# Normalising into a second tile and reloading half the partitions of x, with dummy matmuls, fewer f32 groups and new orders, in an eight-core convolution and feed-forward kernel

## The chip, the cores and the metric

The program runs on all 8 cores of one Trainium2 chip, each core on one image. The time is device microseconds of the slowest core, the median over several executions.

## What is computed

For each of 8 images x of 256 channels by 64 by 64:

```
x = x + conv3x3_mean(ln_c(x))      # ln_c: LayerNorm over the 256 channels of each pixel
t = tokens(x)                      # 4096 tokens of 256 features
n = ln_t(t)                        # LayerNorm over the 256 features
x_ge[p, 0:2]   = first index in 16 features of n that is > 0.5 (three fields of 16)
x_ge[p, 35:37] = n[65], n[66]      # at p = 0 and 1, the only positions that matter
y_add, y_sub   = three layers of 80 x 80 with relu between, weights Wa / Ws
y              = y_add, y_sub or x_ge by marks n[0], n[1], n[2] > 0.5
n[64:96] += 2 * one_hot(round(y[0, 50])), 2 * one_hot(round(y[1, 50])); n[80] += carry
out = t + n
```

## The kernel before

A core holds its image as 128 partitions by 32 slots by 256 channels: a partition is a column parity and an image row (rows of even columns in partitions 0 to 63, of odd ones in 64 to 127), a slot is a pair of columns. `xin` holds x once more for the convolution, 33 slots, the upper 64 partitions shifted by one slot, so that the 3 by 3 mean of a group of two slots is two banded matmuls, one on slots k and k+1, one on k+1 and k+2. `x1` holds x unshifted, and the result is built in it. So x is loaded twice in f32, into `xin` and into `x1`.

The stages, slot by slot:
- SyncE (lines 350 to 398) issues all DMAs in one order: loads of xin in six pieces (slots 0-1, 2-4, 5-8, 9-16, 17-24, 25-32), with bandf, weights and constants behind the third, band behind the fifth, and the five loads of x1 (slots 0-5, 6-13, 14-21, 22-27, 28-31, the chunks 0 to 4 of the second half) strewn in from the fourth on; then the ten stores.
- `x_statistics` (line 423, VectorE) takes mean and variance of two slots. `in_variance`, `in_root_inverse`, `in_quotient`, `in_deviation`, `in_gain`, `in_shift` (lines 454 to 487, VectorE, with a root by ScalarE at line 880, `in_root_of`) make a gain and a shift for each of five input chunks (slots 0-4, 5-8, 9-16, 17-24, 25-32).
- `norm` normalises one slot of xin in place. ScalarE's (line 891) does gain times x plus shift, that of VectorE and GpSimd (line 258) subtracts the mean and multiplies. A piece of two slots (the first of three) is ready when its norms are counted.
- `convolve` (line 1056, PE) makes 16 groups of two slots. Groups 0 to 8 are f32 matmuls on xin (line 1071). From group 9 on, slots are split in two f16 parts by `high` (ScalarE, line 897) and `low` (VectorE or GpSimd, line 272), and a group is four f16 matmuls (line 1076). There are four splits; of their `low`s, 0 and 1 are GpSimd's and 2 and 3 VectorE's. Two PSUM banks are used in turn: group g waits for the addition of group g-2.
- `add_convolution` (line 433, VectorE) adds a group to x1, `x1_statistics` (line 438) takes statistics. `out_variance` to `out_gain` (lines 489 to 526, root by ScalarE, `out_root_of`, line 886) give the second LayerNorm's gain and shift of a chunk; `marks`, `ranks`, `first_marks` (lines 531, 540, 546) find the first feature over the threshold.
- `operators` and `features` (lines 285 to 342, GpSimd) build 128 features for each token of a chunk: the first instruction is `ut` (line 295), the last two are the products into `feat` (line 338).
- `features_in` (PE transposes, line 1092), `features_out` (ScalarE, line 918), `layer1` (1107), `hidden1` (ScalarE, 927), `layer2` (1118), `layer2_rest` (1127), `hidden2` (934), `hidden2_rest` (941), `layer3` (1137 and 1142), each for one chunk, the middle ones for four quarters q of it. layer2 and layer3 are f32.
- `token_major` (VectorE transpose, 553) and `result` (VectorE for chunks 1, 2, 4 and GpSimd for 0 and 3) add the digits to x1; `scale_out` (two slots; ScalarE line 907, VectorE and GpSimd line 281) turns x1 into x1 + its LayerNorm. A chunk's upper half of channels is stored once scaled, the lower half after `result`.

The order of the work on each engine is a list written out by hand (VectorE lines 612 to 760, GpSimd 830 to 849, ScalarE 945 to 1049, PE 1149 to 1219, SyncE 387 to 397), and each engine runs its list strictly in order, so an instruction that waits holds up all behind it.

```
            awaited = list(range(N_OUT))
            for i, (lo, hi) in enumerate(LOADS):
                load_in(i)
...
                while awaited and i >= 2 and B_CHUNKS[awaited[0]][1] <= lo:
                    load_out(awaited.pop(0))
```

## Time and profile before

| | us |
|---|---|
| median of 3 runs (lowest, highest) | 85.96 (85.22, 86.05) |
| the profiled execution, its own time | 85.57 |
| its span on the slowest core (the cores: 81.9 to 83.8) | 83.8 |
| read from memory, written | 9.19 MB, 4.19 MB |

A span runs from the first instruction to the last of one core; the execution's own time has what lies around it too. In the rows PE is TensorE's matmuls and PEld its weight loads, DVE is VectorE, ACT ScalarE, POOL GpSimd, SP SyncE. The granted clock (PEclk) is a share of full speed. Durations of overlapping instructions in a row of the same kind are merged, and the ends of matmuls are modelled.

### The profile page before, as it was taken

How to read it: one execution, taken by the hardware profiler on the slowest of the kernel's cores; microseconds unless marked ns; L12 is line 12 of the kernel's file. 1: busy time of each engine (PE TensorE's matmuls, PEld its weight loads, DVE VectorE, ACT ScalarE, POOL GpSimd, SP SyncE). 2: the span in 40 equal slices, each digit the busy share in tenths (PEclk: the TensorE clock that was granted, in tenths of full speed). 3: DMA queues.
4: the chain of work that ended last, by engine and by line, in shares of the span. 5: the costliest groups of instructions: out<-in, count | busy, mean ns of one | idle time of the engine just before them, and what ended most of it. 6: DMA issues, size and time to landing. Idle time of an engine off the chain costs nothing.

```text
span 83.8 us, 1251 instructions; the slowest of 8 cores (81.9 to 83.8 us)
## 1 busy us (share of the span) xinstructions
PE 59.1 (71%) x316; PEld 27.2 (32%) x316; DVE 59.6 (71%) x185; ACT 57.3 (68%) x121; POOL 40.0 (48%) x116
## 2 busy tenths in 40 slices
PE   0000003999948779969988899969999999999200
PEld 0000002344413142434435343336542553666100
DVE  0116890874998899999996799997999919610650
ACT  6001129240099699999997999969899986897400
POOL 7200001130000288974799526957826888538800
PEclk9999999999999999999999999999999999999965
DMA  0998999999999983000600000000000089999185
GB/s 10 241 182 266 332 283 322 316 303 339 354 340 347 314 309 135 2 0 4 183 4 8 0 0 4 0 0 0 0 0 0 12 255 286 285 281 270 43 227 168
DMA packets 10518, 13.45 MB, mean 161 GB/s; under 512 B 400, under 2 KB 8976, under 8 KB 9872
## 3 DMA queue, kind: packets, MB, share of 16 engines
q1 hardware_dynamic: 10512, 13.39, 52.7%
q8 instruction: 2, 0.03, 0.1%
q14 instruction: 4, 0.03, 0.1%
HBM read 9.19 MB, written 4.19 MB: 160 GB/s over the span
## 4 chain that ended last, share of the span: by engine, by line
PE 34%; DVE 21%; POOL 13%; DMA 11%; ACT 8%; issue 6%; SPq 2%; POOLq 0%; DVEq 0%
DMA consts<-cst 11%; PE ps L1118 10%; PE ps L1071 7%; ACT xin L891 5%; POOL feat L338 4%; DVE out_stat L438 4%; PE ps L1142 4%; PE ps L1137 3%; DVE x L433 3%; DVE in_stat L423 3%; PE ps L1127 3%; PE ps L1107 3%; PE ps L1076 2%; DVE g L531 2%; DVE nlo L272 1%
## 5 line engine op out<-in xcount | busy, mean ns | idle before, releaser
L1071 PE MATMUL ps<-xin,bandf 128*128 128x512 f32 x36 | 19.1, 678 | 16.3 <-ACT xin L891 15.3
L1118 PE MATMUL ps<-h,wsb 128*128 128x384 f32 (+2 forms) x40 | 17.2, 527 | 0.0
L423 DVE BATCH_NORM_STATS2 in_stat<-xin 128x6 f32<-128x512 f32 x17 | 11.1, 695 | 8.0 <-DMA xin<-xoff 7.9
L891 ACT ACTIVATE xin<-xin,norm_shift,norm_gain 128x256 f32<-128x256 f32 x25 | 13.2, 591 | 5.1 <-DVE norm_shift L486 5.1
L1071 PEld LDWEIGHTS ps<-xin,bandf 128*128 128x128 f32 x36 | 7.4, 217 | 26.5 <-issue 23.5
L907 ACT ACTIVATE x<-x,shift,gain 128x256 f32<-128x256 f32 x24 | 13.1, 598 | 0.0
L433 DVE TENSOR_TENSOR x<-ps,x 128x512 f32<-128x512 f32 x16 | 10.8, 677 | 3.0 <-PE ps L1076 1.3
L934 ACT ACTIVATE h<-ps 128x384 f32<-128x384 f32 (+2 forms) x20 | 10.3, 513 | 1.6 <-PE ps L1118 1.2
L438 DVE BATCH_NORM_STATS2 out_stat<-x 128x6 f32<-128x512 f32 x16 | 10.8, 691 | 0.0
L927 ACT ACTIVATE h<-ps 128x384 f32<-128x384 f32 (+2 forms) x20 | 9.4, 506 | 0.2
L295 POOL TENSOR_TENSOR ut<-x,out_stat 128x12 f32<-128x12 f32 (+2 forms) x5 | 1.5, 291 | 16.6 <-DVE shift L525 16.6
L880 ACT ACTIVATE in_root<-in_stat,eps 128x8 f32<-128x8 f32 (+2 forms) x5 | 1.5, 298 | 9.7 <-DVE in_stat L423 9.7
L1118 PEld LDWEIGHTS ps<-h,wsb 128*128 128x128 f32 x40 | 6.6, 190 | 4.4 <-issue 3.9
L553 DVE STREAM_TRANSPOSE yt<-ps 128x192 f32<-128x192 f32 (+2 forms) x5 | 1.9, 389 | 6.9 <-PE ps L1142 6.9
L338 POOL TENSOR_TENSOR feat<-val,msk 128x198 bf16<-128x198 bf16 (+2 forms) x10 | 6.3, 658 | 0.4
L769 POOL TENSOR_TENSOR w_rest<-wsb,w 128x256 f32<-128x256 f32 x1 | 0.7, 669 | 11.6 <-ACT w L864 11.6
L1107 PE MATMUL ps<-featT,w 128*128 128x192 bf16 (+2 forms) x40 | 5.7, 253 | 0.5 <-ACT featT L918 0.3
L1076 PE MATMUL ps<-nhi,band 128*128 128x512 f16 x14 | 5.3, 379 | 0.9 <-DVE x L433 0.9
L1076 PE MATMUL ps<-nlo,band 128*128 128x512 f16 x14 | 5.3, 379 | 0.0
L1107 PEld LDWEIGHTS ps<-featT,w 128*128 128x128 bf16 x40 | 3.2, 97 | 6.0 <-issue 2.2
L918 ACT ACTIVATE featT<-ps 128x768 bf16<-128x768 bf16 (+2 forms) x5 | 4.2, 847 | 0.7 <-PE ps L1092 0.7
L1142 PE MATMUL ps<-h,wsb 128*32 128x192 f32 (+2 forms) x80 | 4.5, 343 | 0.0
(86 smaller groups left out, 101.3 us busy)
## 6 DMA issues: line engine op xcount, KB each, us to landing
xin<-xoff SPq DMA_DIRECT2D x3, 1024.0 KB, 15.7
x<-x SPq DMA_DIRECT2D x2, 1024.0 KB, 20.5
out<-x SPq DMA_DIRECT2D x4, 512.0 KB, 4.2
x<-x SPq DMA_DIRECT2D x2, 768.0 KB, 18.9
out<-x SPq DMA_DIRECT2D x4, 384.0 KB, 2.9
xin<-xoff SPq DMA_DIRECT2D x1, 512.0 KB, 6.9
x<-x SPq DMA_DIRECT2D x1, 512.0 KB, 24.8
out<-x SPq DMA_DIRECT2D x2, 256.0 KB, 2.4
```

The costliest lines, as they stand in the source:

```text
L338: ins = eng.tensor_tensor(by_part[:, :, 0:PARTS, m * NV:(m + 1) * NV], over(val[:, lo:hi, :].unsqueeze(2), shape), over(mask, shape), ALU. ...
L423: in_st.count(v.bn_stats(in_stat[:, j:j + 2, :].rearrange("p w n -> p (w n)"), xin[:, j:j + 2, :].rearrange("p w c -> p c w")))
L433: v.tensor_tensor(cols, ps[:, BANK_CONV + gr % 2, :].rearrange("p (w c) -> p w c", w=GROUP), cols, ALU.add).then_inc(x1_done, 1)
L438: out_st.count(v.bn_stats(out_stat[:, gr * GROUP:(gr + 1) * GROUP, :].rearrange("p w n -> p (w n)"), x1[:, gr * GROUP:(gr + 1) * GROUP, :] ...
L891: eng.activation(xin[:, j, :], xin[:, j, :], ACT.Identity, bias=norm_shift[:, j:j + 1], scale=norm_gain[:, j:j + 1]).then_inc(n_ready[piec ...
L907: ins = eng.activation(x1[:, k, :], x1[:, k, :], ACT.Identity, bias=shift[:, k:k + 1], scale=gain[:, k:k + 1])
L927: act.activation(h1[:, q, 0:width_of(b)], ps[:, BANK_L1 + q % 2, 0:width_of(b)], ACT.Relu).then_inc(h1_ready, 1)
L934: act.activation(h2[:, q, 0:width_of(b)], ps[:, BANK_L2 + q % 2, 0:width_of(b)], ACT.Relu).then_inc(h2_ready, 1)
L1071: ins = pe.matmul(bank, bandf[:, i, :], xin[:, k + i:k + i + GROUP, :], start=i == 0, stop=i == 1)
L1076: ins = pe.matmul(bank, band[:, i, :], src[:, k + i:k + i + GROUP, :], start=n == 0, stop=n == 3)
L1107: ins = pe.matmul(ps[:, BANK_L1 + q % 2, m * half:(m + 1) * half], w1[:, m, :], featT[:, at:at + half], start=True, stop=True)
L1118: pe.matmul(ps[:, BANK_L2 + q % 2, 0:width_of(b)], w2[:, 0:MAIN], h1[:, q, 0:width_of(b)], start=True, stop=True).then_inc(l2_done, 1)
```

## The change

Normalising writes a second tile `xn` in place of `xin`, so the raw slots stay. `x1` is now a view of the first 32 slots of xin. Its lower 64 partitions already hold what x1 needs; the upper 64, which are shifted by one slot, are loaded anew from an input of those 64 rows alone, chunk by chunk, each once all norms of its slots are done. The x loads of before are gone, weights, constants and band are loaded behind all of xin. `norm` of VectorE and GpSimd becomes gain times x plus shift, waiting for the shift. 28 bf16 matmuls on a cleared tile stand ahead of everything on PE, writing the bank of layer 3. Five groups are f32 instead of nine, and slots from 10 on are split in f16, in six splits. All hand-written orders are redone:

- VectorE clears `blank` first. Chunk 0's gain and shift come before the statistics of chunk 1, all four statistics of slots 9 to 16 and `in_variance(2)` come before `norm(v, 0)`, and the statistics of slots 17 to 32 and chunk 3's gain and shift before `add_convolution(0)`. It norms slots 1, 6, 0 (before 0, 1, 6, 8, 28, 32), does `low` 3, 4 and 5: 3 inside the small steps of chunk 1, 4 ahead of those of chunk 2 and 5 inside them; `scale_out` 12, 11 and 0 (before 13, 7, 11).
- GpSimd norms slots 4, 11, 14, 12, 15 first, then does weights_rest, low 1, weights_last, low 0, operators(0), features(0), low 2, operators(1), features(1), norm 32, and the rest as before; no scale_out.
- ScalarE: root 0, norm 3, root 1, norms 2, 5, 7, root 2, norms 13, 8, 10, 9, root 3, high 0, norm 16, weights_first, high 1, weights_second, root 4, norms 21, 20, 23, 24, 19, 17, 18, out root 0, norm 22, the constants, norms 26, 28, 27, 25, high 2, norm 30, scale_out 1, weights_third, high 3, features_out(0), out root 1, hidden1(0,0), high 4 and so on, with high 5 before features_out(1); scale_out 1, 3, 6, 2, 5, 9, 7, 4, 10, 8, 14, 13, 15.
- PE: conv 0 to 7, features_in(0), layer1 (0,0) and (0,1), conv 8, ..., conv 11 ahead of features_in(1), layer3(0) and conv 12 behind it; conv 13 and 14 between layers of chunk 1, conv 14 before features_in(2) and layer2(1,3) and conv 15 behind it.

```diff
--- before
+++ after
+WARM = 28
-F32_GROUPS = 9
-SPLITS = ((18, 21), (21, 25), (25, 29), (29, 33))
+F32_GROUPS = 5
+SPLITS = ((10, 13), (13, 17), (17, 21), (21, 25), (25, 29), (29, 33))
...
         xin = sb("xin", [P, IN_SLOTS, C], F32)
+        xn = sb("xn", [P, IN_SLOTS, C], F32)
-        x1 = sb("x1", [P, SLOTS, C], F32)
+        x1 = xin[:, 0:SLOTS, :]
+        blank = sb("blank", [P, 512], BF16)
...
         def norm(eng, j):
-            eng.wait_ge(in_gain_ready, chunk_of(j) + 1)
-            eng.tensor_scalar(xin[:, j, :], xin[:, j, :], in_stat[:, j, 1:2], norm_gain[:, j:j + 1], ALU.subtract,
-                              ALU.mult).then_inc(n_ready[piece_of(j)], 1)
+            eng.wait_ge(norm_ready, chunk_of(j) + 1)
+            eng.tensor_scalar(xn[:, j, :], xin[:, j, :], norm_gain[:, j:j + 1], norm_shift[:, j:j + 1], ALU.mult,
+                              ALU.add).then_inc(n_ready[piece_of(j)], 1)
...
         @block.sync
-            def load_out(b):
+            def reload(b):
                 lo, hi = B_CHUNKS[b]
-                sp.dma_start(x1[:, lo:hi, :], x_d[:, lo:hi, :]).then_inc(x1_loaded[b], 16)
+                for p in range(piece_of(lo), piece_of(hi - 1) + 1):
+                    wait_normalised(sp, p)
+                sp.dma_start(x1[H:P, lo:hi, :], x_d[:, lo:hi, :]).then_inc(x1_loaded[b], 16)
+            for i in range(len(LOADS)):
                 load_in(i)
-                if i == 2:
+                if i == 1:
                     sp.dma_start(bandf[:, :, :], bandf_d).then_inc(bandf_loaded, 16)
-                    sp.dma_start(weights[:, :], weights_d).then_inc(w_loaded, 16)
-                    sp.dma_start(cst[:, :], cst_d).then_inc(cst_loaded, 16)
-                if i == 4:
-                    sp.dma_start(band[:, :, :], band_d).then_inc(band_loaded, 16)
-                while awaited and i >= 2 and B_CHUNKS[awaited[0]][1] <= lo:
-                    load_out(awaited.pop(0))
-            for b in awaited:
-                load_out(b)
+            sp.dma_start(weights[:, :], weights_d).then_inc(w_loaded, 16)
+            sp.dma_start(cst[:, :], cst_d).then_inc(cst_loaded, 16)
+            sp.dma_start(band[:, :, :], band_d).then_inc(band_loaded, 16)
...
+            reload(0)
+            reload(1)
+            reload(2)
+            reload(3)
+            reload(4)
+            store_upper(1)
             store_upper(0)
-            store_upper(3)
-            store_upper(1)
             store_upper(2)
             store_lower(1)
             store_lower(2)
+            store_upper(3)
             store_lower(0)
...
         @block.vector
             x_statistics(0, 0)
             x_statistics(0, 2)
             x_statistics(0, 3)
-            x_statistics(1, 5)
-            x_statistics(1, 7)
             in_root_inverse(0)
             in_variance(0)
             in_quotient(0)
             in_deviation(0)
+            in_gain(0)
+            x_statistics(1, 5)
+            in_shift(0)
+            x_statistics(1, 7)
+            norm(v, 1)
+            in_root_inverse(1)
             in_variance(1)
-            in_gain(0)
-            in_root_inverse(1)
-            in_shift(0)
             in_quotient(1)
             in_deviation(1)
-            norm(v, 0)
             in_gain(1)
-            norm(v, 1)
             in_shift(1)
             norm(v, 6)
-            norm(v, 8)
-            x_statistics(2, 9)
+            x_statistics(2, 15)
             x_statistics(2, 13)
             x_statistics(2, 11)
-            x_statistics(2, 15)
+            x_statistics(2, 9)
+            in_variance(2)
+            norm(v, 0)
+            in_root_inverse(2)
+            in_quotient(2)
+            x_statistics(3, 21)
+            in_deviation(2)
+            in_gain(2)
+            in_shift(2)
+            x_statistics(3, 19)
+            x_statistics(3, 17)
+            x_statistics(3, 23)
+            x_statistics(4, 27)
+            in_root_inverse(3)
+            in_variance(3)
+            in_quotient(3)
+            x_statistics(4, 29)
+            in_deviation(3)
+            x_statistics(4, 31)
+            in_gain(3)
+            x_statistics(4, 25)
+            in_shift(3)
             add_convolution(0)
-            in_variance(2)
-            in_root_inverse(2)
             add_convolution(1)
-            in_quotient(2)
             x1_statistics(0)
-            in_deviation(2)
+            in_root_inverse(4)
             x1_statistics(1)
-            in_gain(2)
             add_convolution(2)
-            in_shift(2)
-            x_statistics(3, 23)
-            x_statistics(3, 21)
             x1_statistics(2)
-            x_statistics(3, 17)
-            x_statistics(3, 19)
+            in_variance(4)
+            in_quotient(4)
+            out_variance(0)
+            out_root_inverse(0)
+            in_deviation(4)
+            out_quotient(0)
+            in_gain(4)
+            out_deviation(0)
+            in_shift(4)
+            out_threshold(0)
+            marks(0)
+            out_gain(0)
+            ranks(0)
             add_convolution(3)
-            out_root_inverse(0)
-            out_variance(0)
-            in_variance(3)
-            in_root_inverse(3)
-            out_quotient(0)
-            in_quotient(3)
-            out_deviation(0)
-            in_deviation(3)
-            out_threshold(0)
-            in_gain(3)
-            out_gain(0)
-            in_shift(3)
-            marks(0)
+            first_marks(0)
             add_convolution(4)
             x1_statistics(3)
-            ranks(0)
             add_convolution(5)
-            first_marks(0)
             x1_statistics(4)
             add_convolution(6)
-            x_statistics(4, 31)
             x1_statistics(5)
             x1_statistics(6)
-            x_statistics(4, 27)
-            x_statistics(4, 29)
-            x_statistics(4, 25)
             add_convolution(7)
             out_root_inverse(1)
             out_variance(1)
-            in_variance(4)
             out_quotient(1)
-            in_root_inverse(4)
             out_deviation(1)
-            in_quotient(4)
+            low(v, 3)
             out_threshold(1)
             marks(1)
             out_gain(1)
             ranks(1)
-            in_deviation(4)
+            x1_statistics(7)
             add_convolution(8)
-            in_gain(4)
             first_marks(1)
-            in_shift(4)
+            x1_statistics(8)
             add_convolution(9)
-            x1_statistics(7)
-            x1_statistics(8)
             add_convolution(10)
             x1_statistics(9)
-            norm(v, 28)
             x1_statistics(10)
-            add_convolution(11)
-            norm(v, 32)
+            low(v, 4)
             out_variance(2)
             out_root_inverse(2)
+            add_convolution(11)
             out_quotient(2)
-            low(v, 2)
             out_deviation(2)
+            low(v, 5)
             out_threshold(2)
             marks(2)
             out_gain(2)
+            ranks(2)
+            add_convolution(12)
+            add_convolution(13)
             token_major(0)
-            add_convolution(12)
-            ranks(2)
+            first_marks(2)
             x1_statistics(11)
-            first_marks(2)
-            add_convolution(13)
             x1_statistics(12)
             x1_statistics(13)
...
         @block.gpsimd
+            norm(pool, 4)
+            norm(pool, 11)
+            norm(pool, 14)
+            norm(pool, 12)
+            norm(pool, 15)
             weights_rest()
+            low(pool, 1)
             weights_last()
+            low(pool, 0)
             operators(pool, fc, 0)
             features(pool, fc, 0)
-            low(pool, 0)
-            low(pool, 1)
+            low(pool, 2)
             operators(pool, fc, 1)
             features(pool, fc, 1)
-            scale_out(pool, 4)
-            norm(pool, 25)
-            norm(pool, 29)
+            norm(pool, 32)
...
         @block.scalar
             in_root_of(0)
+            norm(act, 3)
             in_root_of(1)
-            convert_constants()
-            norm(act, 4)
-            norm(act, 3)
             norm(act, 2)
-            weights_first()
+            norm(act, 5)
             norm(act, 7)
-            norm(act, 5)
             in_root_of(2)
-            weights_second()
-            norm(act, 12)
+            norm(act, 13)
+            norm(act, 8)
             norm(act, 10)
             norm(act, 9)
-            norm(act, 15)
-            norm(act, 13)
+            in_root_of(3)
+            high(act, 0)
+            norm(act, 16)
+            weights_first()
+            high(act, 1)
+            weights_second()
+            in_root_of(4)
+            norm(act, 21)
+            norm(act, 20)
+            norm(act, 23)
+            norm(act, 24)
+            norm(act, 19)
+            norm(act, 17)
+            norm(act, 18)
+            out_root_of(0)
+            norm(act, 22)
+            convert_constants()
+            norm(act, 26)
+            norm(act, 28)
+            norm(act, 27)
+            norm(act, 25)
+            high(act, 2)
+            norm(act, 30)
+            scale_out(act, 1)
             weights_third()
-            out_root_of(0)
-            norm(act, 11)
-            in_root_of(3)
-            norm(act, 14)
-            norm(act, 16)
-            norm(act, 24)
-            norm(act, 21)
-            norm(act, 17)
-            norm(act, 19)
-            norm(act, 18)
-            norm(act, 20)
-            high(act, 0)
-            norm(act, 22)
-            norm(act, 23)
-            high(act, 1)
+            high(act, 3)
             features_out(0)
             out_root_of(1)
-            scale_out(act, 0)
-            in_root_of(4)
             hidden1(0, 0)
...
         @block.tensor
+            pe.wait_ge(blank_set, 1)
+            for _ in range(WARM):
+                pe.matmul(ps[:, BANK_Y, :], blank[:, 0:P], blank[:, :], start=True, stop=True)
...
                 if gr < F32_GROUPS:
                     for i in range(2):
-                        ins = pe.matmul(bank, bandf[:, i, :], xin[:, k + i:k + i + GROUP, :], start=i == 0, stop=i == 1)
+                        ins = pe.matmul(bank, bandf[:, i, :], xn[:, k + i:k + i + GROUP, :], start=i == 0, stop=i == 1)
```

## Rows read from the trace of the kernel before

**Rows 1.** Page, part 1: busy time, share of the span, instructions

```profile
PE 59.1 (71%) x316; PEld 27.2 (32%) x316; DVE 59.6 (71%) x185; ACT 57.3 (68%) x121; POOL 40.0 (48%) x116
```

**Rows 2.** Stretches: length; PE, PEld, DVE, ACT, POOL busy; PEclk; DMA share; GB/s

```profile
14.98:49.50 34.52, 30.25 (x119) 12.99 (x118) 30.75 (x88) 26.29 (x56) 16.11 (x37) 1.00 0.53 177
15.00:28.00 13.00, 11.68 (x23) 4.72 (x22) 10.70 (x29) 6.15 (x15) 0.67 (x1) 1.00 1.00 336
28.60:38.50 9.90, 7.98 (x31) 3.58 (x30) 9.88 (x26) 9.64 (x20) 7.71 (x17) 1.00 0.34 117
55.60:78.10 22.50, 22.44 (x178) 12.08 (x178) 14.27 (x52) 19.66 (x43) 14.58 (x53) 1.00 0.45 129
```

**Rows 3.** Timeline, VectorE's statistics and a norm: start, duration, what

```profile
8.52 1.30 DVE L423 BATCH_NORM_STATS2 in_stat<-xin 128x6 f32<-128x512 f32 x2 [0.61 <-DMA xin<-xoff]
...
11.05 0.41 DVE L258 TENSOR_SCALAR xin<-xin,in_stat,norm_gain 128x256 f32<-128x256 f32 x1
...
14.98 2.50 DVE L423 BATCH_NORM_STATS2 in_stat<-xin 128x6 f32<-128x512 f32 x4 [2.41 <-DMA xin<-xoff]
```

**Rows 4.** Waits: who waited for whom, us in total, times, longest

```profile
PE ps L1071 <- ACT xin L891: 15.3, 3, 14.0
```

**Rows 5.** Timeline, hand-over of chunks 1 and 2 and what stands beside

```profile
38.88 0.27 POOL L295 TENSOR_TENSOR ut<-x,out_stat 128x16 f32<-128x16 f32 x1 [1.65 <-DVE shift L525]
...
42.25 1.23 POOL L338 TENSOR_TENSOR feat<-val,msk 128x264 bf16<-128x264 bf16 x2
...
49.58 0.23 POOL L295 TENSOR_TENSOR ut<-x,out_stat 128x16 f32<-128x16 f32 x1 [2.35 <-DVE shift L525]
...
53.24 2.29 POOL L338 TENSOR_TENSOR feat<-val,msk 128x264 bf16<-128x264 bf16 x2
...
53.82 1.21 DVE L272 TENSOR_TENSOR nlo<-xin,nhi 128x1024 f16<-128x1024 f32 x1
...
55.59 0.62 PE L1092 MATMUL ps<-identb,feat 128*128 128x128 bf16 x8 [0.67 <-POOL feat L338]
```

**Rows 6.** Timeline, PE's pace: weight loads of f32, a gap, f16 matmuls

```profile
17.57 0.34 PEld L1071 LDWEIGHTS ps<-xin,bandf 128*128 128x128 f32 x1 [0.52 <-issue]
...
18.43 0.34 PEld L1071 LDWEIGHTS ps<-xin,bandf 128*128 128x128 f32 x1 [0.52 <-issue]
19.12 0.19 PEld L1071 LDWEIGHTS ps<-xin,bandf 128*128 128x128 f32 x1 [0.36 <-issue]
19.55 0.19 PEld L1071 LDWEIGHTS ps<-xin,bandf 128*128 128x128 f32 x1 [0.24 <-issue]
...
24.63 1.98 PE L1071 MATMUL ps<-xin,bandf 128*128 128x512 f32 x4 [1.06 <-ACT xin L891]
...
37.26 0.38 PE L1076 MATMUL ps<-nlo,band 128*128 128x512 f16 x1
37.48 0.38 PE L1076 MATMUL ps<-nhi,band 128*128 128x512 f16 x1
```

**Rows 7.** Groups by line: GpSimd's two forms of tensor_scalar

```profile
L281 POOL TENSOR_SCALAR x<-x,gain,shift 128x256 f32<-128x256 f32 x2 | 1.2, 610 | 0.0
L258 POOL TENSOR_SCALAR xin<-xin,in_stat,norm_gain 128x256 f32<-128x256 f32 x2 | 2.6, 1288 | 0.0
```

**Rows 8.** ScalarE's timeline: five norms, a high, hiddens, a scale_out

```profile
23.00 2.57 ACT L891 ACTIVATE xin<-xin,norm_shift,norm_gain 128x256 f32<-128x256 f32 x5 [4.43 <-DVE norm_shift L486]
...
45.91 1.06 ACT L897 ACTIVATE nhi<-xin 128x1024 f16<-128x1024 f32 x1 [0.51 <-POOL xin L258]
46.88 1.07 ACT L927 ACTIVATE h<-ps 128x512 f32<-128x512 f32 x2
...
47.83 1.08 ACT L907 ACTIVATE x<-x,shift,gain 128x256 f32<-128x256 f32 x2
```

126 lines of the change are left out of this document (62 added, 64 removed).

## The prediction

> **What bounds the kernel now.** I read the times of the cores first: the profiled run took 85.57 us, its slowest core spans 83.8 us, so 1.77 us lie outside. Then the engines' shares: PE and VectorE are 71% busy, ScalarE 68% [rows 1]. No single engine is the bound over the whole span, so the table of stretches matters [rows 2]. VectorE works 30.75 us of the 34.52 between 14.98 and 49.50, and from 28.6 to 38.5 it hardly ever stops (9.88 of 9.90). From 55.6 to 78.1 PE takes over (22.44 of 22.50). Before 14.98 VectorE waits for loads; the landings show as the starts of the statistics that wait for them, slots 5 to 8 at 8.52 and slots 9 to 16 at 14.98, the DMA's share being 1.00 in 15 to 28 [rows 2, 3]. Of 15.3 us in which PE waits for ScalarE's norms, 14.0 stand before its first convolution [rows 4]. The first `ut` of a chunk on GpSimd, released by `out_gain`, shows when VectorE has handed it over: chunk 1 at 38.88, chunk 2 at 49.58; chunk 2's features end at 55.53, PE takes them at 55.59 [rows 5], and from there PE alone sets the end. So the path is: loads, then VectorE's list, then GpSimd's features of chunk 2, then a dense PE.
>
> **The loads.** A slot of all 128 partitions is 0.131 MB. Up to and with slots 9 to 16 the queue now holds 17 slots, bandf, weights and constants: 2.23+0.13+0.38+0.10 = 2.84 MB. After the change weights and constants stand behind all of xin, which leaves 2.36 MB. Between the landings at 8.52 (1.18 MB) and 14.98 (2.84 MB) the rate was 257 GB/s, in the full stretch 15 to 28 it was 336 [rows 2, 3]. From 8.52 on the missing 1.18 MB take 4.6 or 3.5 us: landing between 12.0 and 13.1, and I take 12.9, since small rows of weights and constants were part of the slow rate but not all. Gain 2.1 us. At 312 GB/s (between the two rates, nearer to the full stretch) 16 more slots land at 16.3 and 19.6, weights at 20.8, constants and band at 21.4.
>
> **PE's beginning.** 28 bf16 matmuls of 512 columns are added on an idle PE. At full pace a 512-column f16 matmul moves on every 0.22 us, and an f32 one shows as two records 0.43 apart; the first f32 records were 0.86 apart until 18.43 [rows 6]. The column of the granted clock says 1.00 there, but the spacing is that of the 1.2 GHz level, after 14 us without work, and that of 2.4 GHz from 19.12 on. The dummies can start once VectorE has cleared `blank`, near 1.2. Ten at the doubled 0.43 and 18 at 0.22 end near 9.5. The first convolution needs slots 0, 1, 2; `norm(v, 0)` now stands behind four statistics of slots 9 to 16 (four in 2.50 [rows 3]), so it ends at 12.9+2.5+0.15+0.4 = 16.0, not 11.5. PE sits idle for 6.5 us between, and I count its first two convolutions at half pace as before, 6.1 us: 16.0 to 22.1. That costs nothing, as VectorE comes to `add_convolution(0)` only at 22.8: behind the statistics of slots 17 to 32 (eight more, 4.9 us) and two chains of small steps. With the dummies' warmth kept, the two would end at 19.4, which also gains nothing. Bound of the dummies: 0 either way.
>
> **VectorE's list up to the hand-over of chunk 2.** Busy now 30.75 us from 14.98 to 49.50 [rows 2]. Norms of 28 and 32 leave (2 x 0.4 [rows 3]), norm 0 comes in (0.4); of the three lows 3, 4 and 5 (1.2 each [rows 5]) only one stood ahead of this point: +2.4. Everything else (statistics, eleven of the additions, the small steps) is the same: 32.75 us. Waits, by walking the two lists: 0.55 for the last load (19.0 to 19.6); one at `out_root_inverse(0)`; one at `out_root_inverse(1)`. For the first, ScalarE from `in_shift(2)` at 17.4 does four norms at 0.52 [rows 8] and a root (19.8), high 0 (0.84), norm 16, weights_first (weights landed at 20.8), high 1 (1.06), weights_second (0.8), a root, seven norms (3.6), and is at `out_root_of(0)` near 27.3 to 27.6, where VectorE wants it near 26.8: 0.8. For the second, ScalarE does seven norms, high 2, high 3, a scale_out and features_out first and comes at 35.9 against 35.2: 0.7. Together with small gaps 2.4 in place of 3.77. The hand-over comes at 12.9+32.75+2.4 = 48.05, against 49.50: 1.4 us gained.
>
> Two costs inside this. GpSimd gets norms 11, 14, 12, 15, in the form multiply/add with gain and shift; norms of GpSimd today are subtract/multiply and cost 1.29 each, its scale_out of the same size, multiply/add, 0.61 [rows 7]. I take 0.61, that form's; at 1.29 high 0 and so ScalarE and the root come 1.3 us later. And `reload(0)` waits for norm 0 (16.0), queues behind band (21.4) and moves 0.39 MB to 64 partitions. At the 310 GB/s of now it lands at 22.7, at half of that, 24.0; the walk needs it at 22.8, and the wait at the root behind it hides 0.8. So 0 to 0.5; I take 0.2. The later reloads have slack: reload(1) is issued near 19.5 and needed at 29, reload(2) near 28 for 34, reload(4) after GpSimd's norm 32 near 44 for 55. Nothing but stores stands behind them on SP, the first of which is not ready before.
>
> The Trainium skill, "SBUF — State Buffer", section "Door 1: The DMA port swizzle", says that a transfer to one half of the partitions reaches only 8 of 16 ports, 196 against 328 GB/s measured. By that reload(0) takes 2.0 us, lands at 23.4, and the sum below stays within its 0.2. No row of before shows such a transfer.
>
> **GpSimd and PE behind the hand-over.** From `ut` to the end of features(2) now 5.95 us (49.58 to 55.53), of which the two feat products are 2.29; chunk 1's, of the same size, took 1.23. Beside the slow pair VectorE ran low 3 (tensor_tensor, 1.21) [rows 5]; after the change low 5 is over before the hand-over. I count 1.2, with 2.3 as the other end. Features of chunk 2 end at 48.1+4.9 = 53.0 rather than 55.53: 2.5 ahead. PE until then: conversion of groups 5 to 8 to f16 takes 4 x 0.87 = 3.5 us off it (four f32 records at 0.43 against four f16 at 0.22 each [rows 6]), and it has idle time anyway, so only its order counts; conv 14 leaves the dense part and layer2(1,3) of the same 0.86 enters. But ScalarE does not keep pace: it has six highs instead of four (+1.9) and a scale_out group more (+1.1). From `out_root_of(1)` at 36.0 it has 4 hidden1 of 384, 4 hidden2, 2 highs, 2 norms, 6 scale_outs, features_out(1), hidden2_rest, 7 hidden of 512 and 2 roots: 19 us without a gap (a hidden of 512 0.54, one of 384 0.44, a high or a scale_out group 1.06 [rows 8], a features_out 1.0, a norm 0.52), so `features_out(2)` begins at 55.0 against 56.24 and its last hidden2 of chunk 1 ends near 57. PE's layer3(1) ends at 58.5 against 60.24: 1.7 ahead. Behind it PE has the same dense 18 us and the same tail (VectorE's result(4), last store). Scale-outs and stores are reordered: upper half 3 goes out seventh, with group 13 on ScalarE near 74; 1.7 MB stored behind it at some 280 GB/s end with the last result, worth 0 to 0.5; I take 0.1.
>
> **Sum.** 85.57 - 1.7 + 0.1 = 84.0 for an execution like the profiled one (span 82.2). The median of the runs shown is 0.39 above that run, so 84.4.
>
> **Rivals.**
> (a) PE stays at half pace in the thin stretch: slower. Between its second convolution (22.1) and the release of the third (add 0, 23.4), and again while it waits for add 2 and add 3, PE has gaps of 1.3 to 1.5 us. If these leave it at 1.2 GHz, f32 convolutions 2, 3 and 4 take 3.4 us each and f16 ones 1.7: the third ends at 26.8, the fifth at 33.6, the eighth at 38.7, so add 7 comes at 38.7 instead of 34.7: +4.0, part of it (some 1 us) caught up where PE has slack. 84.4+3.0 = 87.4. It decides above 1.6 us of delay. Against it: today a gap of 1.06 us before 24.63 leaves the pace full (four records in 1.98 us [rows 6]), and PE is 81% busy in 28.6 to 38.5 [rows 2], about what it would be then. For it: the gaps are longer and follow more closely. The Trainium skill, "TensorE: Matmul & The Clock Gate", section "HAM oscillation — how this bites in real kernels", has the clock fall again at waits between bursts; by that the 28 dummies, 6.5 us ahead of the first convolution, are lost too. Rows of before show only the cold start.
> (b) The loads and weights come late or GpSimd's norms cost 1.29: ScalarE reaches `out_root_of(0)` 1.3 to 1.6 us later and the whole gain is used up: 84.4+1.3 = 85.7, no change.
> (c) The feat pair at 1.2 and loads at 336 GB/s (12.0): 0.9 more at the loads, most of it passed on where ScalarE follows: 83.4.
>
> **Chances.** Forecast 84.4 with its own surroundings (83.7 to 85.0): 0.40; (c) 0.12; (b) 0.24; (a), with stalls of the redone orders that have the same effect, 0.24. A measurement of this kernel tells about 1% from no change, so the borders are 85.1 and 86.8. Faster: 0.40+0.12 = 0.52; same 0.24; slower 0.24. Range for 8 in 10: 82.7 (c with nothing lost) to 87.0 (most of (a)); the likeliest alone 83.7 to 85.0.
>
> **What would show it.** Slots 9 to 16's statistics at 12.9; first f32 convolution at 16.0, at 0.86 spacing; first addition near 22.8 on a released reload; GpSimd norms at 0.61; `out_root` of chunk 0 near 27.4; `ut` of chunk 2 near 48.1; feat pair of chunk 2 at 1.2; PE's features_in(2) near 53, and PE dense until 76.4. Wrong if PE shows 0.86 spacing after 23, if norm 0 is early, if reload(0) lands after 24, or if VectorE has over 3 us of waits between 20 and 48.

## The result and the profile after

The changed kernel is slower, by 1.2% in one measurement and 2.2% in another, where I had forecast 84.4 us and faster.

| | before | after |
|---|---|---|
| median (lowest to highest) of 4 runs each, us | 85.78 (85.22 to 86.05) | 87.11 (86.45 to 88.19) |
| ratio, 95% interval | | 1.0124 (1.0065 to 1.0184) |
| ratio when the same kernel ran again | | 1.0221 (1.0169 to 1.0272) |
| span of a core, mean over all executions, us | 82.8 | 83.3; 82.8 again |
| span of an execution's slowest core, mean, us | 83.5 to 83.7 | 85.2; 85.0 again |

Ratios leave out executions in a slow state (one die over 1% longer than the other at a lower clock, or a time over 1.5% above the fastest of the same kernel), while medians and mean spans hold all, and since the spread described below can by itself put an execution there, a ratio flatters a kernel that has it.

The profile below is of the second measurement of the changed kernel (`after_again`). In the profile of the first, one core spanned 86.2 us: its last load of `xin` was there at 21.3 (20.7 at the latest on the others), its first addition came at 26.0, and then it lost PE's pace in the way described below. Why its loads were late stays open.

The last two lines of the table are the finding: the mean core has moved by 0.5 us at most, the slowest by 1.5 to 1.6, and the time is that of the slowest. The list of the cores of the changed kernel, with the mean granted clock of each:

```profile
core 0: 81.8 us, clock 0.927
core 1: 84.8 us, clock 0.905
core 2: 83.5 us, clock 0.925
core 3: 81.5 us, clock 0.952
core 4: 82.4 us, clock 0.954
core 5: 83.5 us, clock 0.930
core 6: 84.5 us, clock 0.906
core 7: 82.1 us, clock 0.950
```

Four cores are at 81.5 to 82.4, four at 83.5 to 84.8. The kernel before had two groups too, which the range in my table didn't show: cores 2, 4 and 5 at 81.9 to 82.3, the others at 83.3 to 83.8, and I had worked on core 3, the slowest.

What parts the two groups after the change stands in their timelines. First core 0, of the four shorter spans (start, duration, engine, line, what, idle time before it and who ended it):

```profile
16.14 6.61 PE L1087 MATMUL ps<-xn,bandf 128*128 128x512 f32 x8 [6.88 <-DVE xn L263]
...
23.41 1.29 DVE L440 TENSOR_TENSOR xin<-ps,xin 128x512 f32<-128x512 f32 x2 [0.90 <-DMA xin<-xup]
...
24.25 5.39 PE L1087 MATMUL ps<-xn,bandf 128*128 128x512 f32 x12 [1.49 <-DVE xin L440]
...
26.24 0.69 DVE L440 TENSOR_TENSOR xin<-ps,xin 128x512 f32<-128x512 f32 x1 [0.25 <-PE ps L1087]
...
29.73 0.26 POOL L300 TENSOR_TENSOR ut<-xin,out_stat 128x12 f32<-128x12 f32 x1 [2.52 <-DVE shift L532]
...
48.58 0.27 POOL L300 TENSOR_TENSOR ut<-xin,out_stat 128x16 f32<-128x16 f32 x1 [3.55 <-DVE shift L532]
```

And core 1, of the four longer spans, with four of its f32 weight loads:

```profile
16.08 6.04 PE L1087 MATMUL ps<-xn,bandf 128*128 128x512 f32 x8 [5.73 <-DVE xn L263]
...
24.58 1.29 DVE L440 TENSOR_TENSOR xin<-ps,xin 128x512 f32<-128x512 f32 x2 [1.29 <-DMA xin<-xup]
...
25.42 8.21 PE L1087 MATMUL ps<-xn,bandf 128*128 128x512 f32 x12 [3.30 <-DVE xin L440]
...
29.21 0.69 DVE L440 TENSOR_TENSOR xin<-ps,xin 128x512 f32<-128x512 f32 x1 [2.06 <-PE ps L1087]
...
29.82 0.34 PEld L1087 LDWEIGHTS ps<-xn,bandf 128*128 128x128 f32 x1 [0.52 <-issue]
30.67 0.34 PEld L1087 LDWEIGHTS ps<-xn,bandf 128*128 128x128 f32 x1 [0.52 <-issue]
31.32 0.19 PEld L1087 LDWEIGHTS ps<-xn,bandf 128*128 128x128 f32 x1 [0.31 <-issue]
31.75 0.19 PEld L1087 LDWEIGHTS ps<-xn,bandf 128*128 128x128 f32 x1 [0.24 <-issue]
...
32.68 0.26 POOL L300 TENSOR_TENSOR ut<-xin,out_stat 128x12 f32<-128x12 f32 x1 [5.00 <-DVE shift L532]
...
51.53 0.27 POOL L300 TENSOR_TENSOR ut<-xin,out_stat 128x16 f32<-128x16 f32 x1 [3.55 <-DVE shift L532]
```

Both cores begin PE's first convolution at 16.1. On core 1 the first addition then waits 1.29 us for `reload(0)` and PE stands idle for 3.30 us. Its twelve f32 matmuls of convolutions 2 to 4 take 8.21 us, not 5.39: the weight loads come 0.86 apart until 31.32 and 0.43 after, the two paces of [rows 6], 1.2 and 2.4 GHz. VectorE waits 2.06 us for the third addition instead of 0.25 (0.75 to 2.06 on the four slow cores, 0.25 or 0.26 on the others), chunk 0 is handed over at 32.68 rather than 29.73, chunk 2 at 51.53 rather than 48.58, and the core ends 3.0 us later. The difference of 2.95 is complete at chunk 0 and nothing behind it gives any back: 1.17 of it is the later first addition (24.58 against 23.41), 1.8 the longer wait at the third. The same stretch in both cores (PE, PEld, DVE, ACT, POOL busy, granted clock, DMA share, GB/s), core 0 first:

```profile
25.00:34.00 9.00, 7.64 (x23) 2.67 (x21) 8.60 (x28) 8.41 (x19) 5.85 (x18) 1.00 0.45 101
```

```profile
25.00:34.00 9.00, 8.58 (x14) 3.51 (x15) 6.80 (x25) 5.98 (x15) 3.77 (x9) 0.66 0.08 19
```

At a clock of 0.66 PE is busier (8.58 against 7.64) and gets through fewer instructions (14 against 23); VectorE and ScalarE lose 1.8 and 2.4 us of work.

The page of this execution (core 1), against [rows 1]: every engine has more busy time, PE by 7.6 us, with 9.2 us of dummies in its first 10.4; its granted clock in slices of 2.1 us is below.

```profile
PE 66.7 (79%) x344; PEld 30.6 (36%) x344; DVE 60.6 (71%) x184; ACT 59.6 (70%) x124; POOL 41.4 (49%) x119
...
PEclk9999998555975569999999999999999999999995
```

### The profile page after: what moved, and what is told of

It reads as the page before. It is cut to its first block, busy times and chain, and to the rows that moved or that the text cites. A ratio compares the mean times of both kernels' runs of the same rounds, so it can differ in the third digit from the quotient of the medians.

```text
span 86.2 us, 1324 instructions; the slowest of 8 cores (81.8 to 86.2 us)
## 1 busy us (share of the span) xinstructions
PE 66.0 (77%) x344; PEld 30.4 (35%) x344; DVE 60.6 (70%) x184; ACT 59.7 (69%) x124; POOL 41.4 (48%) x119
## 4 chain that ended last, share of the span: by engine, by line
PE 38%; DMA 24%; DVE 12%; ACT 10%; POOL 7%; issue 4%; SPq 2%; ACTq 0%; POOLq 0%
PE ps L1134 14%; DMA xin<-xoff 12%; DMA xin<-xup 12%; PE ps L1087 4%; PE ps L1158 4%; PE ps L1123 4%; PE ps L1143 4%; PE ps L1153 3%; PE ps L1092 3%; DVE in_stat L430 3%; ACT nhi L906 3%; ACT xn L900 3%; ACT featT L927 2%; POOL xn L263 2%; DVE xin L440 2%
## 5 line engine op out<-in xcount | busy, mean ns | idle before, releaser
L1087 PE MATMUL ps<-xn,bandf 128*128 128x512 f32 x20 | 14.6, 905 | 11.0 <-DVE xn L263 6.8
L900 ACT ACTIVATE xn<-xin,norm_shift,norm_gain 128x256 f32<-128x256 f32 x24 | 12.9, 590 | 5.5 <-DVE norm_shift L493 5.5
L916 ACT ACTIVATE xin<-xin,shift,gain 128x256 f32<-128x256 f32 x26 | 14.2, 605 | 0.0
L440 DVE TENSOR_TENSOR xin<-ps,xin 128x512 f32<-128x512 f32 x16 | 10.6, 676 | 3.6 <-PE ps L1087 2.1
L1087 PEld LDWEIGHTS ps<-xn,bandf 128*128 128x128 f32 x20 | 5.7, 297 | 19.6 <-issue 19.6
L263 POOL TENSOR_SCALAR xn<-xin,norm_gain,norm_shift 128x256 f32<-128x256 f32 x6 | 4.4, 746 | 14.2 <-DVE norm_shift L493 14.2
L445 DVE BATCH_NORM_STATS2 out_stat<-xin 128x6 f32<-128x512 f32 x16 | 10.6, 688 | 0.0
L1067 PE MATMUL ps<-blank 128*128 128x512 bf16 x28 | 8.0, 456 | 1.2 <-DVE blank L414 1.2
L906 ACT ACTIVATE nhi<-xn 128x1024 f16<-128x1024 f32 (+1 forms) x6 | 6.1, 1012 | 1.2 <-POOL xn L263 1.2
L277 POOL TENSOR_TENSOR nlo<-xn,nhi 128x1024 f16<-128x1024 f32 (+1 forms) x3 | 5.9, 1966 | 0.4 <-ACT nhi L906 0.4
```

What stands on the lines that cost most here:

```text
L440: v.tensor_tensor(cols, ps[:, BANK_CONV + gr % 2, :].rearrange("p (w c) -> p w c", w=GROUP), cols, ALU.add).then_inc(x1_done, 1)
L445: out_st.count(v.bn_stats(out_stat[:, gr * GROUP:(gr + 1) * GROUP, :].rearrange("p w n -> p (w n)"), x1[:, gr * GROUP:(gr + 1) * GROUP, :] ...
L900: eng.activation(xn[:, j, :], xin[:, j, :], ACT.Identity, bias=norm_shift[:, j:j + 1], scale=norm_gain[:, j:j + 1]).then_inc(n_ready[piece ...
L906: eng.activation(nhi[:, lo - SPLIT_LO:hi - SPLIT_LO, :], xn[:, lo:hi, :], ACT.Copy).then_inc(hi_ready[i], 1)
L916: ins = eng.activation(x1[:, k, :], x1[:, k, :], ACT.Identity, bias=shift[:, k:k + 1], scale=gain[:, k:k + 1])
L1087: ins = pe.matmul(bank, bandf[:, i, :], xn[:, k + i:k + i + GROUP, :], start=i == 0, stop=i == 1)
```

## The experiments

None leaves out any of the computation, and each is timed against the kernel before. "Cores" gives the mean span of a core and that of the slowest core over all executions.

### 1. The dummies away

```diff
-WARM = 28
+WARM = 0
```

> The 28 dummy matmuls ahead of PE's work are left out, nothing else. In the changed kernel's profile they end at 9.1 us, PE idles 5.7 to 8.2 us, and the first eight f32 records take 5.8 to 6.7 us on all eight cores. Theory A (the dummies are lost in the gap, and cost nothing): first eight records 6.1 to 6.7 us, every core's hand-over of chunk 2 as before this edit, time 87.1 within 1%. Theory B (the dummies do harm, since the clock's fall after them lands on the convolutions that VectorE waits for): without them the granted clock stays 1.00 in the profile as in the kernel before, convolutions 2 to 4 go at full pace on all cores, and the slowest core's span falls to 84, time about 85.5.

Median 87.11, ratio 1.0216 (1.0158 to 1.0274); cores 83.1 and 84.8. The time is that of the change. The first eight f32 records took 5.1 to 6.6 us, against 5.3 to 6.6 behind the dummies: what 28 matmuls that end at 8.7 to 10.4 give is gone at 16. Five cores had 7.0 to 7.1 us in convolutions 2 to 4, so theory B fell too.

### 2. PE's gap filled with 8, then with 16 matmuls

```diff
             convolve(1)
+            for _ in range(8):
+                pe.matmul(ps[:, BANK_Y, :], blank[:, 0:P], blank[:, :], start=True, stop=True)
             convolve(2)
```

> Eight more dummy matmuls on the cleared tile stand between convolution 1 and convolution 2 (1.7 us at full pace). Theory C (two of eight cores lose 1.5 to 2 us because PE idles 2.4 to 4.3 us after convolution 1 and goes on at half pace): no core shows convolutions 2 to 4 in more than 5.5 us, no VectorE wait over 0.5 us for the third addition, the slowest core loses 1.5 to 2 us of span, time 85.5 to 86. Rival D (it is the late loads that cost, whatever the clock): the slowest core keeps waits of 1.5 us or more for the reload and of 2 to 3 us for the weights, and the time stays at 87 within 0.5.

Median 85.85, ratio 1.0019 (0.9975 to 1.0062); cores 82.5 and 83.9. Eight cheap matmuls (1.89 us) give nearly all of the loss back. Three cores of the profiled execution still ran at half pace. One of them, core 7, and then core 4, which stayed at 5.39 behind a gap hardly shorter than the 2.22 and 2.27 us that lost it on cores 2 and 6:

```profile
20.73 1.89 PE L1168 MATMUL ps<-blank 128*128 128x512 bf16 x8
...
25.37 7.08 PE L1087 MATMUL ps<-xn,bandf 128*128 128x512 f32 x12 [2.75 <-DVE xin L440]
```

```profile
25.32 5.39 PE L1087 MATMUL ps<-xn,bandf 128*128 128x512 f32 x12 [2.13 <-DVE xin L440]
```

With 16 in place of 8 in the same lines:

> Sixteen dummies between convolutions 1 and 2 instead of eight. With eight, three of eight profiled cores still went at half pace after idle gaps of 2.1 to 2.7 us. Theory C (the gap ahead of convolution 2 decides): all eight cores show 12 f32 records of convolutions 2 to 4 in 5.4 us, no wait over 0.6 us for the third addition, and the time is 0.3 to 0.8 us under that with eight (85.1 to 85.6). Rival F: where the reload is there early the sixteen dummies themselves (3.5 us) hold convolution 2 up, VectorE waits 0.5 to 1.2 us on the cores that were undisturbed, and the time is no better than with eight (85.9).

Median 85.46, ratio 1.0002 (0.9972 to 1.0032); cores 82.7 and 83.6. All eight cores took 5.31 to 5.39 us for convolutions 2 to 4, and the slowest core came 1.5 us sooner than after the change. Yet the third addition now waited 0.3 to 2.25 us, since the fill itself holds convolution 2 up where it is not needed. So the pace is shown to be most of the loss, and this fill repays about what it costs.

### 3. Weights' conversion moved behind the norms

```diff
-            weights_first()
             high(act, 1)
-            weights_second()
             in_root_of(4)
...
             out_root_of(0)
+            weights_first()
             norm(act, 22)
             convert_constants()
+            weights_second()
...
-            weights_rest()
             low(pool, 1)
-            weights_last()
             low(pool, 0)
+            weights_rest()
+            weights_last()
```

> ScalarE's weights_first and weights_second and GpSimd's weights_rest and weights_last are moved behind the second root of chunk 0, so that nothing of the front waits for the weights' load. In the changed kernel ScalarE stood 0 to 3.4 us (3.4 on the slowest core) at that load, with high 1, the root of chunk 4 and seven norms behind it. Theory D (late loads cost through the in-order list of ScalarE): the slowest core's hand-over of chunk 2 comes 1 us or more earlier, time 86. Theory C (only PE's pace costs): the wait of VectorE moves from the root to the reload or to convolution 2, the hand-over of the slowest core moves by under 0.5, time 87.

Median 88.03, ratio 1.0308 (1.0234 to 1.0382); cores 84.3 and 86.0: worse. From the third addition to `ut` of chunk 0 it took 4.33 us, not 3.48. `ut` did not wait for GpSimd's conversions but for VectorE's small steps, and two of these, which now ran beside the conversions, took 0.54 and 0.64 us instead of 0.17 each. Core 0 (0.54 to 0.55 and 0.63 to 0.64 on all eight):

```profile
31.55 0.67 POOL L774 TENSOR_TENSOR w_rest<-wsb,w 128x256 f32<-128x256 f32 x1 [5.47 <-ACT w L873]
31.70 0.54 DVE L517 TENSOR_TENSOR out_sd<-out_quotient,out_root 128x6 f32<-128x6 f32 x1
...
32.74 0.81 POOL L779 TENSOR_TENSOR w_last<-w_rest,w_second 128x256 f32<-128x256 f32 x1 [0.53 <-ACT w_second L878]
32.95 0.64 DVE L531 TENSOR_SCALAR gain<-rstd 128x6 f32<-128x6 f32 x1
...
33.73 0.21 POOL L300 TENSOR_TENSOR ut<-xin,out_stat 128x12 f32<-128x12 f32 x1 [0.18 <-DVE shift L532]
```

What waiting for the weights costs ScalarE is not settled by this.

### 4. Norm 0 ahead of the statistics of slots 9 to 16

```diff
             norm(v, 1)
+            norm(v, 0)
...
             in_variance(2)
-            norm(v, 0)
```

> norm(v, 0) is put right behind norm(v, 1), ahead of the chain of chunk 1. PE's first convolution then starts near 11.5 instead of 16, 2.4 us behind the dummies, and reload(0) is issued at 11.5 instead of 15.8. Theory D (the reload is late because it is issued late): it lands at 22.5 or earlier on all cores, the waits of 0.7 to 1.6 us at the first addition vanish, time 86. Theory E (it is late because it stands behind all other loads in the queue, and these end late): it lands as before, 22.8 to 26. Theory C: the first two convolutions run at full pace (3.5 us), end near 15, PE then idles 8 us until the first addition, and convolutions 2 to 4 start at half pace on all eight cores: each core waits 1.5 to 2 us at the third addition, time 88.

Median 86.60, ratio 1.0165 (1.0078 to 1.0253); cores 83.7 and 84.7; in the profile the spread is nearly gone, on the slow side (83.2 to 84.2). Core 1:

```profile
10.92 3.67 PE L1087 MATMUL ps<-xn,bandf 128*128 128x512 f32 x8 [1.07 <-ACT xn L900]
...
24.09 8.36 PE L1087 MATMUL ps<-xn,bandf 128*128 128x512 f32 x12 [9.50 <-DVE xin L440]
```

This kernel shows the pace twice. Where the first eight records come 1.03 to 1.78 us behind the dummies (four cores), they are at full pace, 3.67 us; where they come 2.37 to 2.69 us behind (the other four), they take 5.16 to 5.37. Then PE idles for 7 to 9.5 us, and the next twelve take 6.85 to 8.36 on all eight cores; seven wait 2.06 for the third addition and one 1.73. And `reload(0)`, issued at 12.3 to 13.2 instead of 15.3 to 16.1, was there only some 0.5 us sooner in the mean of the cores (first additions at 23.0 to 24.3 instead of 23.1 to 24.6): they still waited 0.94 to 1.44 us. So it is hardly norm 0 that holds it.

### 5. Reload of all 128 partitions

```diff
-                sp.dma_start(x1[H:P, lo:hi, :], x_d[:, lo:hi, :]).then_inc(x1_loaded[b], 16)
+                sp.dma_start(x1[:, lo:hi, :], x_d[:, lo:hi, :]).then_inc(x1_loaded[b], 16)
```

> The changed kernel with reloads of all 128 partitions (the lower half rewrites what is there), so twice the bytes. Reload(0) of 64 partitions landed 7.1 to 10.1 us after its issue near 16, the later ones of 0.52 MB in 5.3 to 6.3. Theory P (a load to half the partitions goes at half rate, so the bytes double for nothing): landings within 0.6 us of those, first additions wait 0.8 to 2 as before, time 87.1 within 0.7. Theory Q (the rate is that of all ports either way): reload(0) lands 1.2 us later, the first additions wait 2 to 3, time 88 or more.

Ratio 0.9842 (0.9762 to 0.9923), but from two of four executions (83.59 and 84.48; the other two took 86.17 and 86.75); median of all 85.33, cores 82.0 and 83.2. Twice the bytes of reload, and the median is 2% under the change's 86.95 and 87.11, which neither theory had. That it also beats the kernel before (85.47) is not shown by four executions. The reloads land 0.3 to 1.0 us later: median us from issue to landing, core 2, the change first, then this kernel.

```profile
xin<-xup SPq DMA_DIRECT2D x2, 512.0 KB, 5.4
xin<-xup SPq DMA_DIRECT2D x2, 384.0 KB, 6.3
```

```profile
xin<-x SPq DMA_DIRECT2D x2, 1024.0 KB, 6.4
xin<-x SPq DMA_DIRECT2D x2, 768.0 KB, 6.6
```

A stretch of each in which only reloads run (DMA share and GB/s are the last two columns), in the same order:

```profile
31.50:33.50 2.00, 1.99 (x9) 0.55 (x8) 2.00 (x4) 2.00 (x4) 1.62 (x10) 1.00 0.91 221
```

```profile
30.00:33.00 3.00, 2.82 (x12) 0.83 (x10) 3.00 (x6) 2.98 (x6) 2.59 (x11) 1.00 1.00 307
```

221 GB/s at a share of 0.91 against 307 at 1.00: half of the partitions go at 0.72 of the rate, so that half of the bytes take some 70% of the time. The rule of the Trainium skill that I had weighed ("SBUF — State Buffer", "Door 1: The DMA port swizzle", 196 against 328 GB/s) agrees in kind. But `reload(0)` of 128 partitions made the first addition wait 0 to 0.81 us, less than the 0.9 to 1.6 of the half one, and the first additions came at 23.3 in the mean of the cores instead of 23.9. In this profile (86.17 us) two cores still went at half pace, behind gaps of 2.63 and 4.05 us, and spanned 83.5 and 84.2; the other six 81.3 to 82.7. That halving the load saves little is shown; why the full one is better for the first addition is not.

### 6. All repairs of the beginning at once

Norm 0 early as in 4, `reload(0)` ahead of weights and constants on SP, 26 matmuls in PE's gap, and ScalarE's and GpSimd's weight conversions spread between norms and lows.

```diff
+            reload(0)
             sp.dma_start(weights[:, :], weights_d).then_inc(w_loaded, 16)
...
             norm(act, 20)
+            weights_first()
             norm(act, 23)
             norm(act, 24)
+            weights_second()
```

> The changed kernel with norm 0 early, reload(0) queued directly behind xin and ahead of weights, constants and band, the weights' conversion moved back by three norms on ScalarE and interleaved on GpSimd, and 26 dummies between convolutions 1 and 2. Theory E (the reload's place in the queue sets its landing): it lands 1 to 1.5 us earlier than with norm 0 early alone (21.5 to 22), VectorE's waits at the first addition fall from 0.9-1.4 to under 0.3, the hand-over of chunk 0 comes at 28 to 28.5 on an undisturbed core, slowest core 82.5, time 84.5. Rival R (the loads' end itself is late on some core, and the root of chunk 0 behind the weights takes the place of the wait): hand-over of chunk 0 no earlier than 29.2, time 85.5 to 86.

Median 87.09, ratio 1.0179 (1.0126 to 1.0232); cores 84.1 and 85.2. A miss. The reload's wait went, so its place in the queue does set its landing. But the last load of `xin` took its place: VectorE waited 0.6 to 1.6 us for it on all eight cores (in experiment 4 on one, 0.26), and the first additions came at 23.7 to 24.9. And the 26 matmuls ended 2.5 to 5.4 us before the gap did on seven cores, whose next twelve records took 7.1 to 8.3 us; on the eighth 0.93 us were left, and they took 5.39. Core 5:

```profile
14.59 5.78 PE L1168 MATMUL ps<-blank 128*128 128x512 bf16 x26
25.73 7.53 PE L1087 MATMUL ps<-xn,bandf 128*128 128x512 f32 x12 [5.37 <-DVE xin L440]
```

### 7. The kernel before with dummies, 44 and 28

```diff
+            pe.wait_ge(blank_set, 1)
+            for _ in range(44):
+                pe.matmul(ps[:, BANK_Y, :], blank[:, 0:P], blank[:, :], start=True, stop=True)
```

Nothing else of the change is in it, but the tile that is cleared for them.

> The kernel before with one part of the change alone: 44 dummies on PE ahead of the first convolution, sized to end near 12.9 at full pace, its first convolution starting at 12.7 to 14.0. Theory G (the cold start sets the slowest core of the kernel before, through VectorE's waits of 0.9 to 1.5 us for the second addition on five of eight cores, and 0 to 0.5 on the others): the first 16 f32 records take 7 us instead of 8.6 to 10, the wait for the second addition vanishes, all cores' spans fall to 81 to 82.3, time 84.2 (ratio 0.985). Rival H (that wait only hides another, as the x load or the root): spans of the slow cores fall by under 0.5, ratio within 1%.

Median 84.08, ratio 0.9855 (0.9812 to 0.9898); cores 81.9 and 82.4. This beats both kernels, and no core waits for the second addition any more. Core 7:

```profile
10.64 2.75 PE L1059 MATMUL ps<-blank 128*128 128x512 bf16 x12
13.38 3.67 PE L1078 MATMUL ps<-xin,bandf 128*128 128x512 f32 x8
...
18.66 3.67 PE L1078 MATMUL ps<-xin,bandf 128*128 128x512 f32 x8 [1.62 <-DVE x L436]
```

With 28, the number of the change:

> The kernel before with the change's own 28 dummies alone, which end near 9.1, some 4 us ahead of its first convolution at 12.7 to 14; with 44, which end near 12.5, all its convolutions went at full pace and the ratio was 0.9855. If the distance to the real work decides (theory C): the first 16 f32 records take 8.6 to 10 us again on half of the cores or more, ratio 0.995 to 1.003. Rival T (any early activity is enough): 7.2 to 7.6 us on all cores, ratio 0.985.

Median 85.38, ratio 1.0016 (0.9984 to 1.0048); cores 82.8 and 83.6. Core 3:

```profile
1.18 8.27 PE L1059 MATMUL ps<-blank 128*128 128x512 bf16 x28 [1.18 <-DVE blank L410]
12.94 10.12 PE L1078 MATMUL ps<-xin,bandf 128*128 128x512 f32 x16 [3.50 <-ACT xin L894]
```

Dummies that run up to the first convolution save 1.4%; ones that end 2.8 to 4.8 us ahead of it save nothing, the sixteen records taking 8.75 to 10.12 us on all cores. The wait that the 44 end is VectorE's for the second addition, which in the kernel before was 0.45 to 1.5 us on cores 0, 1, 3, 5, 6 and 7 and none on cores 2 and 4.

### 8. The change again, and both repairs with and without the first dummies

> The changed kernel as it is, beside the others of this call. Its single executions so far had a mean over all cores of 83.3 us of span and a mean slowest core of 85.2, against 82.8 and 83.6 of the kernel before. Theory C plus P (late reload everywhere, half pace on some cores): the same again, two to five of eight cores with convolutions 2 to 4 in 6.9 us or more, time 87.1, ratio 1.012 to 1.02. Rival S (the first measurement was an unlucky chip): ratio within 1% of 1.

Median 86.95, ratio 1.0221 (1.0169 to 1.0272); its profile is the one above: four of eight cores at half pace (6.89, 7.08, 8.21, 8.39 us), and exactly these have the four long spans.

The edits of 5 and the 8 matmuls of 2 together:

> The changed kernel with reloads of all 128 partitions and eight dummies between convolutions 1 and 2, both repairs at once. Alone the first gave a mean core of 82.0 and a slowest of 83.2, the second 82.5 and 83.9. If the two losses are separate (theory C plus P): no core with half pace in convolutions 2 to 4 or one at most, mean core 81.6, slowest 82.3, time 84.3, ratio 0.985. If they are one loss seen twice (an early reload shortens PE's gap as well): as reload_128 alone, time 84.5 to 85.3.

Median 84.60 beside 85.26 for the kernel before, ratio 0.9882 (0.9844 to 0.9921); cores 81.7 and 82.7. One core of the profile is at half pace (core 3, gap 2.40, records 7.08, span 83.9). The same with `WARM = 0`:

> As r128_fill8 without the 28 dummies at the start. Theory A (the first dummies do nothing, being 5.7 to 8.2 us ahead of the first convolution): same time as r128_fill8 within 0.3, first eight records 5.1 to 6.6 us in both. Rival (they keep the clock's windows in step, or help the later recovery): slower by 0.5 or more.

Median 85.26, ratio 0.9983 (0.9944 to 1.0022); cores 82.0 and 83.3.

| mean of the slowest core, us | no fill | 8 matmuls |
|---|---|---|
| reload of 64 partitions | 85.0 to 85.2 | 83.9 |
| reload of 128 partitions | 83.2 | 82.7 |

Each repair alone takes 1.1 to 2.0 us off the slowest core, both together 2.3 to 2.5, where their sum would be 2.9 to 3.3. That would fit two repairs of one gap, but with 4 to 12 executions of each kernel, on several chips, it is not shown. The missing first dummies cost 0.7 us in the last pair and nothing in the first experiment; the timelines of the pair show no wait that differs by it, and it stays open.

## Why the prediction was wrong

**The step that failed.** The sum had PE at full pace in convolutions 2 to 4 on every core, with nothing for the pace (it stood in rival (a), behind a gap of 1.3 us), and 0.2 for the wait for `reload(0)`. In the profile above the gap before convolution 2 is 2.8 to 3.7 us on seven of eight cores, `reload(0)` is waited for 0.85 to 1.58 us, and on four cores the twelve records take 6.9 to 8.4 us instead of 5.4. VectorE's list shows what that costs. From the statistics of slots 9 to 16 to the hand-over of chunk 2 the sum had 32.75 us of work and 2.4 of waits. Core 0, then core 1 (length; PE, PEld, DVE, ACT, POOL busy; PEclk; DMA share; GB/s):

```profile
12.98:48.58 35.60, 27.83 (x118) 12.14 (x118) 33.47 (x90) 29.57 (x61) 18.61 (x41) 0.87 0.43 115
```

```profile
12.91:51.53 38.62, 30.06 (x118) 13.06 (x118) 33.38 (x89) 29.06 (x60) 18.59 (x40) 0.82 0.40 107
```

The work is 0.6 to 0.7 over the sum on both, the waits are 2.1 on core 0 and 5.2 on core 1. Two of the signs that I had named for being wrong are there: spacing of 0.86 after 23, and a `reload(0)` that lands after 24 (on four cores).

**The base of the sum.** I took 1.7 us off the profiled execution, whose slowest core is core 3. Its span of 83.8 and its hand-over at 49.58 [rows 5] hold a wait of 1.17 us for the cold second convolution (PE's first sixteen records 9.54 us). Core 4 of the same execution had no such wait, handed chunk 2 over at 47.68 and ended at 81.9. Core 3, then core 4:

```profile
20.18 0.69 DVE L433 TENSOR_TENSOR x<-ps,x 128x512 f32<-128x512 f32 x1 [1.17 <-PE ps L1071]
```

```profile
47.68 0.23 POOL L295 TENSOR_TENSOR ut<-x,out_stat 128x16 f32<-128x16 f32 x1 [2.35 <-DVE shift L525]
```

The changed kernel's quick cores hand over at 48.3 to 49.2 (forecast 48.1) and end at 81.5 to 82.4 (forecast 82.2). So the walk through the queues was near, and this base alone would not have spoilt the forecast of the time: with all eight cores at 82.4 or less, and the 2.1 us that lie outside the span here, it would have been 84.5. But it hid what the gain is. Cores 2, 4 and 5 of the kernel before end at 82.1 in the mean, the four quick ones after at 82.0: a core that hardly waited for the cold second convolution (0.45 us on core 5, nothing on 2 and 4) gains nothing. The gain that I forecast was in the main this wait of the slow cores, which 44 dummies take away as well (84.08).

**The loads** (forecast: statistics of slots 9 to 16 at 12.9): 12.2 to 13.0 in the profile above. Right.

**PE's beginning** (first convolution at 16.0 at 0.86 spacing, the dummies worth 0): 15.4 to 16.2, spacing 0.86 at first, the eight records in 5.3 to 6.6 us, and the time without the dummies the same. Right for this kernel; with both repairs in, 0.7 us hung on them. That I put them at 0 for "PE's beginning" as such was too wide: on the kernel before, 44 of them are worth 1.4%.

**`reload(0)`** (0 to 0.5, taken 0.2): this term was mis-sized. Over both profiles of the change the first addition waits 0.7 to 1.6 us on all cores but one and starts at 23.1 to 26.0. Experiment 4 showed that an early issue hardly helps, 6 that its place in the queue counts, and 5 that it moves at 0.72 of the rate of a transfer to all partitions. The wait of 0.8 at the root of chunk 0, which I thought would hide part of it, did not come: there ScalarE waited 0.5 to 3.0 us for VectorE.

**Rival (a)** came partly true. It had PE back at 1.2 GHz behind gaps of 1.3 to 1.5 us for all convolutions, on every core, at +3.0. What the runs show: over all profiles, gaps before convolution 2 of up to 1.95 us left the full pace each time, and gaps from 2.03 (lost) to 3.64 us (kept) went either way (in the profile above 3.06, 3.10 and 3.23 kept it on cores 4, 3 and 7, and 2.76, 3.26, 3.30 and 3.65 lost it on cores 5, 6, 1 and 2); from 3.65 us up each gap lost it. Nor does the pace always fall in the gap: on core 2, behind its 3.65 us, the first weight loads still come 0.43 to 0.54 apart, and 0.85 only from 1.4 us into the work. So what decides is not the gap's length alone, and it stays open. Only convolutions 2 to 4 suffer, on two to five of eight cores, for up to 3.0 us. I had worked out the gap before convolution 2 as 1.3 us (22.1 to 23.4). It was 3.30 on core 1, of which 1.29 is the wait for the reload, 2.8 to 3.7 on six others, and 1.49 on core 0: the two risks that I priced apart are one chain. And the price falls on some cores only, and one core in eight is enough to set the time. I had given 0.24 to a case on all cores or none.

**GpSimd** (norms 0.61, feat pair of chunk 2 at 1.2): 0.54 each for the four that were priced, and 1.26. Right. ScalarE stood up to 1.2 us at the weights in the profile above and was still ahead of VectorE at the root of chunk 0, so rival (b) fell. **The end** (features_in(2) at 53.0, layer3(1) over at 58.5): 53.7 and 58.4 on core 0.

What rival (c) needed, loads at 336 GB/s, did not come.

## What to carry to other kernels

Before a gain is taken off the slowest of several cores, read the list of all cores and ask what makes that core slow: a gain that a quick core already has is the removal of one wait, and there may be a cheaper way to remove it. Where an order puts PE's first small bursts ahead of waits, a few matmuls on a cleared tile that reach up to the burst are worth more than many that end 3 us or more before it, and a late load ahead of PE's release is paid twice, as the wait and as the pace. When both branches of a change depend on one gap, price them as one chain.
